# A graph network's middle stage with statistics instructions, centred weights and another order of its DMA queue

**Profile.** One profiled execution on the slowest core, in us unless ns is written; L12 is line 12 of the kernel. 1 busy time (PEld: TensorE's weight loads), 2 busy tenths in 40 slices (PEclk: granted clock), 3 DMA queues, 4 the chain that ended last, 5 costly groups with the idle time before them and its releaser, 6 DMA issues.

```text
span 1835.3 us, 57953 instructions
## 1 busy us (share of the span) xinstructions
PE 982.5 (54%) x16034; PEld 861.0 (47%) x16034; DVE 1393.5 (76%) x3746; ACT 907.0 (49%) x2770; POOL 1196.0 (65%) x1193
## 2 busy tenths in 40 slices
PE   0546777877777789376751455544444499300000
PEld 0335666766666778265541444444444488300000
DVE  2458999989889899899951454545554599699999
ACT  0277666666666433277772333333333323566663
POOL 0777777777777078555547777777777557744442
PEclk9978888888888999656675666666666699755555
DMA  2135555555455434266643444444444443233332
GB/s 59 37 66 116 123 129 122 126 119 124 117 119 121 107 94 103 85 198 204 201 167 73 103 101 110 100 109 101 109 101 108 100 111 103 79 103 112 105 112 81
DMA packets 278228, 204.61 MB, mean 111 GB/s; under 512 B 94470, under 2 KB 246461, under 8 KB 278142
## 3 DMA queue, kind: packets, MB, share of 16 engines
q1 hardware_dynamic: 238078, 167.44, 32.2%
q0 software_dynamic: 25088, 25.74, 8.3%
q10 hardware_dynamic: 14976, 10.39, 2.2%
HBM read 125.32 MB, written 77.73 MB: 111 GB/s over the span
## 4 chain that ended last, share of the span: by engine, by line
POOL 34%; DVE 22%; issue 21%; ACT 5%; PE 5%; DMA 4%; DVEq 3%; SPq 3%; POOLq 2%; ACTq 0%
POOL work L552 20%; POOL work L511 7%; POOL acc L302 6%; DVE work L1105 4%; DVE work L1090 3%; DMA work<-in_x 2%; DVE work L962 2%; PE bank L1161 2%; DVE work L1095 2%; DVEq L297 1%; DVE onehot L906 1%; DVE acc L1026 1%; ACT acc L640 1%; POOL work L540 1%; DVE work L963 1%
## 5 line engine op out<-in xcount | busy, mean ns | idle before, releaser
L1161 PE MATMUL bank<-steprow,onehot 128*128 128x65 bf16 (+1 forms) x14208 | 585.4, 207 | 315.7 <-DVE onehot L906 287.8
L1161 PEld LDWEIGHTS bank<-steprow,onehot 128*128 128x128 bf16 x14208 | 556.2, 107 | 344.8 <-DVE acc L302 190.6
L511 POOL DMA_INDIRECT work<-in_x,idx_now x392 | 425.0, 1084 | 166.4 <-issue 113.8
L552 POOL DMA_INDIRECT work<-hs_dram,idx_now x392 | 380.4, 970 | 132.8 <-issue 119.1
L906 DVE TENSOR_SCALAR onehot<-node_of,rel 128x512 bf16<-128x512 bf16 x768 | 254.6, 373 | 0.2 <-issue 0.2
L734 ACT ACTIVATE work<-work,ewe 128x64 f32<-128x64 f32 x392 | 98.9, 335 | 308.2 <-DMA work<-hs_dram,idx_now 308.2
L302 POOL TENSOR_TENSOR acc<-acc,work 128x260 f32 (+1 forms) x208 | 168.6, 810 | 118.5 <-ACT work L667 62.0
L934 DVE TENSOR_TENSOR work<-work 128x520 f32<-128x520 f32 x98 | 67.7, 691 | 233.5 <-ACT work L604 233.4
L302 DVE TENSOR_TENSOR acc<-acc,bank 128x260 f32 (+1 forms) x384 | 160.9, 419 | 60.2 <-issue 50.6
L927 DVE TENSOR_SCALAR onehot<-node_of,rel 128x512 bf16<-128x512 bf16 x416 | 200.7, 559 | 1.6 <-PE bank L1161 1.2
L667 ACT ACTIVATE work<-bank 128x260 f32<-128x260 f32 (+1 forms) x208 | 78.3, 385 | 157.2 <-PE bank L1161 126.0
(11 more groups left out here) (183 smaller groups left out, 1792.3 us busy)
## 6 DMA issues: line engine op xcount, KB each, us to landing
steprow<-rows_dram SPq DMA_DIRECT2D x488, 97.5 KB
rows_dram<-work SPq DMA_DIRECT2D x98, 390.0 KB, 3.8
x_dram<-work SPq DMA_DIRECT2D x49, 256.0 KB, 2.0
hs_dram<-work SPq DMA_DIRECT2D x49, 256.0 KB, 2.2
work<-x_dram SPq DMA_DIRECT2D x49, 256.0 KB, 2.7
work<-in_ef SPq DMA_DIRECT2D x97, 128.0 KB
work<-in_x SPq DMA_DIRECT2D x48, 256.0 KB, 2.8
out<-work SPq DMA_DIRECT2D x48, 256.0 KB, 2.2
```

What stands on the lines that cost most here:

```text
L511: nc.gpsimd.indirect_dma_start(g1[u][:, o:o + D], None, x[:, :], bass.IndirectOffsetOnAxis(ap=idx_now[u][:, n:n + 1], axis=0)).then_inc(s_ ...
L552: nc.gpsimd.indirect_dma_start(g3[u][:, n * D:(n + 1) * D], None, hs_d[:, :], bass.IndirectOffsetOnAxis(ap=idx_now[u][:, n:n + 1], axis=0) ...
L1161: last = T.matmul(u[:, q, 0:cols], onehot[:, n, t, q * P:(q + 1) * P], steprow[:, 4 * v + n, t, part, 0:cols], start=(t == 0 and part == 0 ...
```

**Timings so far.**

| | before |
|---|---|
| time, median of 3 runs | 1834.6 us (1834.33 to 1837.57) |
| profiled execution, its own time | 1837.09 us |
| its span | 1835.3 us |
| middle stage, from the first issue of an x load to the first issue of stage three's indices | 748.5 to 955.8 us, 207.3 us |
| busy in it: PE / DVE / ACT / POOL | 129.99 / 191.54 / 140.06 / 107.48 us |
| batch-norm statistics in the last stage (128x64 each, 392) | 203 to 205 ns each, 8 in 1.10 us |
| batch-norm aggregates there (392) | 153 ns mean, 8 in 0.64 us |
| landing of an h store, median | 2.2 us after its issue |

**Reference program.**

```python
def _L0_gnn_ref(node_feats, edge_feats, src, dst, W, b):
    m = node_feats[src] + edge_feats
    ...
    a = ex / jnp.maximum(denom[dst], 1e-38)
    agg = jax.ops.segment_sum(m * a, dst, num_segments=N)
    return jax.nn.relu(agg @ W.T + b) + node_feats

def _L1_gnn_ref(x, edge_index, edge_weight, W, bias, prelu_w):
    ...
    dinv = jnp.where(deg > 0, jax.lax.rsqrt(jnp.maximum(deg, 1e-12)), 0.0)
    norm = dinv[src] * ew * dinv[dst]
    h = x @ W.T
    out = jax.ops.segment_sum(h[src] * norm[:, None], dst, num_segments=N) + bias
    return jnp.where(out > 0, out, prelu_w * out)

x = _layernorm(x + _L0_gnn_ref(x, ...), axis=-1)
x = _layernorm(x + _L1_gnn_ref(x, ...), axis=-1)
```

**Modification.** The first weights and bias are halved, so that `max(acc, 0) + x` is half of z and x is added once; EPS becomes EPS/4. VectorE writes that sum to `x1s` (not back to `acc`) and takes mean and variance with batch-norm instructions. TensorE transposes the raw sum, and the second weights are centred once by a product with I - (ones/64 in each half). ScalarE makes the inverse deviation with Ln and Exp. GpSimd multiplies it by dinv for the scaling of h, and makes x1 in two passes into `sq` (two buffers, stored from there). The lags of all engines change; SyncE calls load_x first in a turn, then the two stores. Cut to its core:

```diff
@@ -67,7 +67,8 @@
     node_of[:] = (Q * p[None, :] + np.arange(Q)[:, None])[None] - WIN // 2
     shift = np.zeros((P, P))
     shift[p[:64], p[:64] + 64] = 1.0
-    kept = np.concatenate([ident, shift], 1)
+    same_half = (p[:, None] // D == p[None, :] // D) / D
+    kept = np.concatenate([ident, shift, ident - same_half], 1)
     i = np.arange(HALF_BLOCKS)
     order = np.stack([4 * (i // 2) + i % 2, 4 * (i // 2) + 2 + i % 2])
     setup = np.zeros((P, STEPS + 4 * HALF_BLOCKS + 2 + WIN))
...
@@ -209,9 +211,11 @@
         var, mean, rstd, rdin = [cb.take(NODES) for _ in range(4)]
         g3 = [cb.take(8 * D) for _ in range(4)]
         stats = [cb.take(8 * 6).rearrange("p (n s) -> p n s", s=6) for _ in range(2)]
-        mv = [cb.take(8 * 2).rearrange("p (n s) -> p n s", s=2) for _ in range(2)]
-        inv = [cb.take(8) for _ in range(2)]
+        mv = [cb.take(8 * 2).rearrange("p (n s) -> p n s", s=2) for _ in range(4)]
+        inv = [cb.take(8) for _ in range(4)]
         lnv = [cb.take(8) for _ in range(2)]
+        hdv = [cb.take(8) for _ in range(4)]
+        epsq = cb.take(1)
         epst, omslo = cb.take(1), cb.take(1)
         rows3_w = [cb.take(8 * R) for _ in range(2)]
         parts3_w = [cb.take(8 * 3 * R // 2).bitcast(BF16) for _ in range(2)]
...
@@ -456,14 +460,14 @@
 
             def store_x1(b, u, i):
                 sp.wait_ge(S["x1m"], b + 1)
-                sp.dma_start(own_view(x1_d, b), x1s[u].rearrange("p (n f) -> p n f", f=D)).then_inc(s_x1st[u], 16)
+                sp.dma_start(own_view(x1_d, b), sq[u].rearrange("p (n f) -> p n f", f=D)).then_inc(s_x1st[u], 16)
 
             def store_h(b, u, i):
                 sp.wait_ge(S["hs_out"], b + 1)
                 sp.dma_start(own_view(hs_d, b), hst[u].rearrange("p (n f) -> p n f", f=D)).then_inc(s_hsst[u], 16)
 
             sp.wait_ge(ph[0]["added"], STEPS)
-            staged(sp, (8, store_x1, 4), (11, store_h, 2), (0, load_x, 4))
+            staged(sp, (0, load_x, 4), (8, store_x1, 2), (10, store_h, 2))
 
 
             def next_idx(c, u, i):
...
@@ -528,17 +532,26 @@
             def by_node(t, b):
                 return t[:, bass.ds(8 * b, 8)].unsqueeze(2).broadcast_to([P, 8, D])
 
-            def add_x(b, u, i):
-                pool.wait_ge(S["z1"], b + 1)
-                nc.gpsimd.tensor_tensor(nodes(b), nodes(b), xin[u].rearrange("p (n f) -> p n f", f=D), ALU.add).then_inc(S["z"], 1)
-
-            def x1_mul(b, u, i):
-                pool.wait_ge(S["z_rstd"], b + 1)
+            pool.wait_ge(S["dinv_sqrt"], 1)
+            nc.gpsimd.tensor_tensor(dinv[:, :], dinv[:, :], rdin, ALU.mult).then_inc(S["dinv_ready"], 1)
+            pool.wait_ge(S["dinv_ready"], 1)
+
+            def node_scale(b, u, i):
+                pool.wait_ge(S["z_inv"], b + 1)
                 if not first(b, 4):
-                    pool.wait_ge(s_x1st[u], 16 * i)
-                    pool.wait_ge(S["x1_t"], b - 3)
-                nc.gpsimd.tensor_tensor(x1s[u].rearrange("p (n f) -> p n f", f=D), nodes(b), by_node(rstd, b), ALU.mult).then_inc(S["x1m"], 1)
-            staged(pool, (0, add_x, 4), (6, x1_mul, 4))
+                    pool.wait_ge(S["hs_out"], b - 3)
+                held(pool)
+                nc.gpsimd.tensor_tensor(hdv[u], inv[u], at(dinv[:, :], 8 * b, 8), ALU.mult).then_inc(S["z_hd"], 1)
+
+            def make_x1(b, u, i):
+                if not first(b):
+                    pool.wait_ge(s_x1st[u % 2], 16 * (2 * i + u // 2))
+                z = x1s[u].rearrange("p (n f) -> p n f", f=D)
+                y = sq[u % 2].rearrange("p (n f) -> p n f", f=D)
+                nc.gpsimd.tensor_tensor(y, z, mv[u][:, :, 0].unsqueeze(2).broadcast_to([P, BATCH, D]), ALU.subtract).then_inc(S["zc"], 1)
+                pool.wait_ge(S["zc"], b + 1)
+                nc.gpsimd.tensor_tensor(y, y, inv[u].unsqueeze(2).broadcast_to([P, BATCH, D]), ALU.mult).then_inc(S["x1m"], 1)
+            staged(pool, (2, node_scale, 4), (2, make_x1, 4))
 
 
             for u in range(2):
...
@@ -680,25 +693,19 @@
             late_moves(ph[0])
 
 
-            nc.scalar.preload_act_table_set("sqrt_and_others")
             act.wait_ge(S["deg_max"], 1)
-            nc.scalar.activation(dinv[:, :], dinv[:, :], ACT.Sqrt).then_inc(S["dinv_sqrt"], 1)
-
-            def square(cen, sum2, done):
-                def f(b, u, i):
-                    act.wait_ge(S[cen], b + 1)
-                    if not first(b):
-                        act.wait_ge(S[sum2], b - 1)
-                    held(act)
-                    nc.scalar.activation(sq[u].rearrange("p (n f) -> p n f", f=D), accn[:, bass.ds(8 * b, 8), 0:D], ACT.Square).then_inc(S[done], 1)
-                return f
-
-            def deviation(var_ready, done):
-                def f(b, u, i):
-                    act.wait_ge(S[var_ready], b + 1)
-                    held(act)
-                    nc.scalar.activation(at(rstd, 8 * b, 8), at(var, 8 * b, 8), ACT.Sqrt).then_inc(S[done], 1)
-                return f
+            nc.scalar.activation(dinv[:, :], dinv[:, :], ACT.Ln).then_inc(S["dinv_ln"], 1)
+            act.wait_ge(S["dinv_ln"], 1)
+            nc.scalar.activation(dinv[:, :], dinv[:, :], ACT.Exp, scale=-0.5).then_inc(S["dinv_sqrt"], 1)
+
+            def inverse_z(b, u, i):
+
+                act.wait_ge(S["z_mv"], b + 1)
+                if not first(b, 4):
+                    act.wait_ge(S["x1m"], b - 3)
+                nc.scalar.activation(lnv[u % 2], mv[u][:, :, 1], ACT.Ln, bias=epsq).then_inc(S["z_ln"], 1)
+                act.wait_ge(S["z_ln"], b + 1)
+                nc.scalar.activation(inv[u], lnv[u % 2], ACT.Exp, scale=-0.5).then_inc(S["z_inv"], 1)
 
             def evac2(b, u, i):
                 act.wait_ge(S["x1_t"], b + 1)
...
@@ -709,15 +716,15 @@
             def scale_h(b, u, i):
 
                 act.wait_ge(S["hsp"], b + 1)
+                act.wait_ge(S["z_hd"], b + 1)
                 if not first(b):
-                    act.wait_ge(s_hsst[u], 16 * i)
+                    act.wait_ge(s_hsst[u % 2], 16 * (2 * i + u // 2))
                     act.wait_ge(S["hs_acc"], b - 1)
-                held(act)
                 for n in range(BATCH):
-                    last = nc.scalar.activation(hst[u][:, n * D:(n + 1) * D], h_p[u][:, n * D:(n + 1) * D], ACT.Copy,
-                                                scale=at(dinv[:, :], BATCH * b + n))
+                    last = nc.scalar.activation(hst[u % 2][:, n * D:(n + 1) * D], h_p[u % 2][:, n * D:(n + 1) * D], ACT.Copy,
+                                                scale=hdv[u][:, n:n + 1])
                 last.then_inc(S["hs_out"], 1)
-            staged(act, (2, square("z_cen", "z_sum2", "z_sq"), 2), (8, evac2, 2), (4, deviation("z_var", "z_std"), 2), (9, scale_h, 2))
+            staged(act, (2, inverse_z, 4), (3, scale_h, 4), (1, evac2, 2))
 
 
             def weight_rows(c, u, i):
...
@@ -894,6 +900,9 @@
             link(V.scalar_tensor_tensor(idxf, quad_f, float(NODES - Q), idxf, ALU.mult, ALU.add))
             link(V.scalar_tensor_tensor(idxf, win_f, float(Q - P * NODES), idxf, ALU.mult, ALU.add))
             link(V.tensor_copy(idx_h[:, :], idxf))
+            dve.wait_ge(S["weights_d"], 16 * 7)
+            V.tensor_scalar(w0[:, :], w0[:, :], 0.5, None, ALU.mult)
+            V.tensor_scalar(b0r[:, 0:D], b0r[:, 0:D], 0.5, None, ALU.mult)
             V.memset(sc[:, 15:16], 0.0).then_inc(S["tables"], 1)
 
 
...
@@ -1009,11 +1018,11 @@
 
 
             dve.wait_ge(ph[0]["added"], STEPS)
+            V.tensor_scalar(rdin, accn[:, :, D], 0.0, None, ALU.is_gt)
+            V.memset(epsq, EPS / 4)
             V.tensor_scalar(dinv[:, :], accn[:, :, D], 1.0e-12, None, ALU.max).then_inc(S["deg_max"], 1)
-            V.tensor_scalar(rdin, accn[:, :, D], 0.0, None, ALU.is_gt)
-            dve.wait_ge(S["dinv_sqrt"], 1)
-            link(V.reciprocal(dinv[:, :], dinv[:, :]))
-            link(V.tensor_tensor(dinv[:, :], dinv[:, :], rdin, ALU.mult))
+            dve.wait_ge(S["w1_c"], 1)
+            V.tensor_copy(w1[:, :], bank[4][:, 0:P]).then_inc(S["w1_ready"], 1)
 
             def nodes(b):
                 return accn[:, bass.ds(8 * b, 8), 0:D]
...
@@ -1023,38 +1032,33 @@
 
             def relu_x(b, u, i):
                 dve.wait_ge(s_xin[u], 16 * (i + 1) + (16 if isinstance(b, int) and b == CHUNKS - 1 else 0))
-                V.scalar_tensor_tensor(nodes(b), nodes(b), 0.0, xin[u].rearrange("p (n f) -> p n f", f=D), ALU.max, ALU.add).then_inc(S["z1"], 1)
-
-            def centre(ready, summed, done):
-
-                def f(b, u, i):
-                    dve.wait_ge(S[ready], b + 1)
-                    V.reduce_sum(at(mean, 8 * b, 8), nodes(b), AX_X).then_inc(S[summed], 1)
-                    dve.wait_ge(S[summed], b + 1)
-                    V.scalar_tensor_tensor(nodes(b), by_node(mean, b), -1.0 / D, nodes(b), ALU.mult, ALU.add).then_inc(S[done], 1)
-                return f
-
```

(63 more changed lines are left out.)

**Effect.** Run time went up by 2.8%.

| | before | after |
|---|---|---|
| time, median | 1835.14 us (4 runs, 1834.33 to 1837.57) | 1887.1 us (4 runs, 1882.57 to 1888.54) |
| profiled execution, its own time; span | 1837.09 us; 1835.3 us | 1888.54 us; 1886.8 us |
| middle stage, first x load to first index load of stage three | 748.5 to 955.8, 207.3 us | 749.05 to 1006.02, 257.0 us |

The changed kernel takes 1.0277 times as long (95% interval 1.0256 to 1.0297), about 52 us more. The middle stage alone grew by 49.7 us.

A forecast was written before the change was run, and what follows sets the result against it. A loop of waits over two turns was taken to bound the middle stage: 7.5 us, 24 loops of 8.45 and 1.7 give 212 us, 5 more than before, with little else changed; 1840 us predicted, range 1822 to 1858.

The forecast's parts named there:

- the sign: Whole kernel: slower, the middle stage taking 5 us more; chances 0.52 slower, 0.21 within 0.2%, 0.27 faster.
- VectorE bounds the kernel before: Middle stage: VectorE, busy 19.66 of 20 us, sets a turn of about 3.9 us; the change cuts it to about 2.9.
- a loop spanning two turns sets the new turn: Middle stage: a loop of waits through SyncE's stores of x1 and h, not an engine, sets 4.2 us a turn.
- the loop takes 8.45 us: Middle stage: scaling 1.74, evacuation 0.58, Ln and Exp 0.6, GpSimd 2.6, x1 store's issue 0.35, landing 2.29, handovers 0.3.
- the x1 store's issue: Loop term in SyncE's queue, ahead of the h store: about 0.35 us.
- the 2.29: Loop term: from the h store to the next scaling, 2.29 us, read at 942.96 to 945.25.
- The sum: Middle stage: 7.5 us to the first scaling, 24 loops of 8.45, last scaling 1.7: 212 us, against 207.3 before.
- The first scaling: Start of the middle stage: comes after 7.5 us, with no reciprocal of dinv ahead and fewer lags.
- Rival: Middle stage: loop not closed, GpSimd's 3 us sets the turn, 49 turns save about 45 us, 1790 us; chance of faster 0.27.
- GpSimd's multiplication of 128x8: GpSimd in the middle stage: one tiny multiplication, estimated at 0.5 us from a wider pass at 256 and 512 columns.

**Why the prediction had the sign right and the size wrong.**

The main cause of the slowdown is a closed loop of waits over ScalarE, GpSimd, VectorE, SyncE's in-order queue and the two buffers of h. It took 10.3 us for every two batches, where the kernel before needed 3.9 us for one. With SyncE's two store lags shortened from 8 and 10 to 6 and 7, and nothing else touched, the changed kernel took 1801.9 us instead of 1887.1; with four buffers for h and SyncE's order as changed, 1801.0 us.

- Step: VectorE bounds the kernel before, and its work in a turn shrinks to about 2.9 us, so it no longer sets the turn. Right in the changed kernel, where VectorE was busy 12.7 to 13.6 of 20 us. The 2.9 was too low: once the loop was opened, VectorE set the turn again at about 3.2 us (18.98 of 20 us busy), since the relu, 0.66 us by itself, began while GpSimd's passes ran and took 1.05 us on average there.
- Step: a loop spanning two turns sets the new turn. The scaling of h needs the store of two batches before, and that stands in SyncE's order behind a load and a store which both need the inverse deviation, issued after an earlier scaling. Right, link by link. Storing h one turn later closed the same loop over a single turn, and the kernel took 2113.3 us.
- Step: the loop takes 8.45 us. This is the step that failed. One pass measured 10.34 us. Scaling to the end of Exp took 2.66 (2.92 forecast without handovers), from there to the end of GpSimd's second pass 2.67 (2.6). But from there to the issue of the h store it took 2.02 us, where 0.35 was forecast for the x1 store's issue; and from its issue to the next scaling 2.99, where 2.29 was forecast.
- The 2.02 us is the load. I named the load and the relu as a link, but summed only the branch over the x1 store. The relu can start when GpSimd's first pass is done (841.46), but the second pass begins at once and ends at 842.58, and the relu ends only 0.55 us after that: it takes 1.43 us instead of 0.66. The load's issue takes 0.41 more, and SyncE comes to the x1 store at 844.00, 1.4 us after x1 is ready.
- The 2.99 us is the landing behind two transfers issued within the 1.3 us before it; the 2.29 was read from the end of the stage, where no loads are left. In the changed kernel's own last turns, without loads, a scaling follows every 4.05 us, near the 4.2 that the forecast had for the whole stage, and with the load put back behind the stores alone the loop fell to 8.3 us and the kernel took 1850.8 us. These lines of the timeline show the last turns (the h store issued at 997.35, the scalings at 995.77, 999.85 and 1003.88):

```profile
995.77 1.74 ACT L724 ACTIVATE work<-bank,work 128x64 f32<-128x64 f32 x8 [1.36 <-DMA hs_dram<-work]
...
997.35 0.43 SPq L467 DMA_DIRECT2D hs_dram<-work  x1
...
999.85 1.74 ACT L724 ACTIVATE work<-bank,work 128x64 f32<-128x64 f32 x8 [1.42 <-DMA hs_dram<-work]
...
1003.88 1.75 ACT L724 ACTIVATE work<-bank,work 128x64 f32<-128x64 f32 x8 [2.29 <-DMA hs_dram<-work]
```

- The sum: the forecast of 1840 was 47 us short, and 45 of them lie in the stage (257.0 us, 212 forecast). Its 24 loops took 245.5 us from the first scaling (758.36) to the last (1003.88), 10.2 on average instead of 8.45, which is 43 us: most took 10.3 to 10.5, the last ones 8.1 to 8.4, and the first 16.5, since in SyncE's order its h store stands behind the loads of eleven batches. The first scaling came after 9.3 us, where 7.5 was forecast, and that is 2 us more.
- Rival: it ends faster if the loop isn't closed, about 1790 us, with GpSimd at 3 us a turn setting the pace. The loop was closed. Opened by the shorter lags, it left 1801.9 us, 1.8% less than before (interval 1.6 to 2.0%), and the engine that set the pace was VectorE, not GpSimd (18.98 and 14.6 of 20 us busy). Issuing the loads first did no harm by itself: in the kernel before, that change alone measured 0.9997 (0.9982 to 1.0011).

**What to carry to other kernels.**

When several engines are chained through rings of buffers, write down for each reuse wait (here: the scaling waits until the store of h two batches before has landed) what stands ahead of that event in the in-order streams it passes through, and follow it back until it meets itself; latency of that loop divided by the batches it spans is a lower bound of the turn, whatever the engines' loads. If it bounds the turn, take an event out of the path (a shorter lag of the store) or let the loop span more batches (more buffers): each gave 85 us here. Add up every branch of the loop, with durations from turns in which all its neighbours run: the forecast failed on a branch that it named and didn't add up, and on a landing read where no loads ran.

**What the runs showed of the hardware.**

VectorE's relu, which reads two operands from SBUF, took 0.66 us while GpSimd was idle, at the stage's start, and up to 1.43 us when it began during a GpSimd pass. The statistics weren't slowed: 8 of them took 1.10 to 1.11 us alone and beside passes, also with the shorter lags, where 41 of the 49 groups ran beside one. These two lines of the timeline are the first relus of the changed kernel; the first took 0.72 us, because GpSimd was busy with its multiplication of dinv until 0.18 us after it began:

```profile
752.09 0.72 DVE L1039 SCALAR_TENSOR_TENSOR work<-acc,work 128x512 f32<-128x512 f32 x1 [1.83 <-DMA work<-in_x]
...
754.79 0.66 DVE L1039 SCALAR_TENSOR_TENSOR work<-acc,work 128x512 f32<-128x512 f32 x1
```

In the changed kernel all 45 relus that began during a pass ended 0.54 to 0.56 us after the pass did, whether they overlapped it by 0.2 or by 0.9 us. So the relu isn't slowed evenly; it gets nearly nowhere until the pass is over. In the other order the pass waits: with the shorter lags a relu that began first kept its 0.66 us, and the pass behind it took 1.44 instead of 1.04. So VectorE and GpSimd don't meet only at the semaphores here.

```profile
761.76 0.66 DVE L1039 SCALAR_TENSOR_TENSOR work<-acc,work 128x512 f32<-128x512 f32 x1
761.88 1.44 POOL L553 TENSOR_TENSOR work<-work 128x512 f32<-128x512 f32 x1
```

The Trainium skill says in "GPSIMD Engine Reference", Key points, that GpSimd shares its SBUF interfaces with VectorE and contends with VectorE instructions that have two SBUF inputs; the trace agrees, 1.43 against 0.66 us for the relu, and the statistics with their one input weren't slowed.

By the medians, the h store of 256 KB landed 2.2 to 2.3 us after its issue where no load had been issued in the 2 us ahead of it, and 3.0 to 3.1 us where a load and another store had been issued in the 1.3 us before it. GpSimd's multiplication of 128x8 took 216 ns on average, where the forecast had drawn 0.5 us from wider passes; with four buffers for h the same multiplication took 610 ns, and no run isolates why.
